# Attention block on 8 cores: more dummy matmuls and an early table load at the start, another order of the first mix, and the last tile in two pieces

## The edit

At the start there are 28 dummy matmuls in place of 10. ScalarE issues the read of the norm vectors, which was in SyncE's queue, and then runs an exponential on one column. The first mix no longer makes one task after the other: it takes k = 0 of both tasks and then k = 1 of both. At the end, the second tile of the last half image is made in two pieces of 256 columns, the last of them in a bank of `ps_scores`; each piece has its own residual and store. The read of x for the last half image is issued one step sooner, ahead of the store of the half image before it.

```diff
-WARM = 10
+WARM = 28
@@ sync
-            sp.dma_start(norm_vectors[:].rearrange("p k t -> p (k t)"), norms).then_inc(vectors_loaded, DMA_INC)
...
+                if last_chunk == 0 and done == HALF_IMAGES - 1:
+                    load_again(done)
                 if last_chunk == 0 and done >= 1:
                     store(done - 1)
-                if last_chunk == 1 and 0 <= done < HALF_IMAGES:
+                if last_chunk == 1 and 0 <= done < HALF_IMAGES - 1:
                     load_again(done)
...
-            for t in range(CT):
-                sp.wait_ge(y_ready, CT * half + t + 1)
-                sp.dma_start(out_half[half // HALVES, half % HALVES, :, t], y[:, half % 2, t]
+            for n, (t, cols, _) in enumerate(LAST_PIECES):
+                sp.wait_ge(y_ready, CT * half + n + 1)
+                sp.dma_start(out_half[half // HALVES, half % HALVES, :, t, cols], y[:, half % 2, t, cols]
                              ).then_inc(stored[half % 2], DMA_INC)
@@ scalar
+            act.dma_start(norm_vectors[:].rearrange("p k t -> p (k t)"), norms).then_inc(vectors_loaded, DMA_INC)
+            act.wait_ge(half_ready, 1)
+            nc.scalar.activation(table_warm[:], minus_half[:], ACT.Exp).then_inc(table_loaded, 1)
             act.wait_ge(mixw_done, 1)
             nc.scalar.mul(mixw_hi[:], ps_fold[:, 0], SCALE).then_inc(fold_hi, 1)
@@ vector
+            def last_residual():
+                half = HALF_IMAGES - 1
+                dve.wait_ge(again_loaded[half % 2], DMA_INC * (half // 2 + 1))
+                for n, (t, cols, bank) in enumerate(LAST_PIECES):
+                    dve.wait_ge(last_piece_done, n + 1)
+                    here = y[:, half % 2, t, cols]
+                    nc.vector.scalar_tensor_tensor(here, bank, out_b[:, t:t + 1], here,
+                                                   ALU.add, ALU.add).then_inc(y_ready, 1)
@@ tensor
+        LAST_PIECES = [(0, slice(0, BANK), ps_out[:, 0]),
+                       (1, slice(0, BANK // 2), ps_out[:, 1, 0:BANK // 2]),
+                       (1, slice(BANK // 2, BANK), ps_scores[:, 1, 0:BANK // 2])]
...
+            def first_mix():
+                for k in range(CT):
+                    pe.wait_ge(first_ready, k + 1)
+                    for task in PROLOGUE:
+                        chans = slice(task[2] * P, (task[2] + 1) * P)
+                        last = split_product(bank_of(task), (mixw_hi[:, k, chans], mixw_lo[:, k, chans]),
+                                             (h_hi[:, 0, k, 0:BANK], h_lo[:, 0, k, 0:BANK]), k == 0, k == CT - 1)
+                        if k == CT - 1:
+                            last.then_inc(task_done, 1)
...
-            for task in PROLOGUE:
-                run_task(task)
+            first_mix()
...
-                for t in range(CT):
+                for t, cols, bank in LAST_PIECES:
                     for m in range(KB):
-                        last = chunk_product(out_banks(half)[:, t], half, m, t)
-                    last.then_inc(last_tile_done, 1)
+                        last = chunk_product(bank, half, m, t, cols)
+                    last.then_inc(last_piece_done, 1)
```

More of the change, by code:

```diff
@@ L123, in attention_block @@
         y = sb("y", [P, HALVES, CT, BANK])
+        table_warm = sb("table_warm", [P, 1])
         x_second = y[:].rearrange("p h t n -> p (h t n)").rearrange("p (t n) -> p t n", t=CT)
@@ L161, in attention_block @@
         gain_ready = sem("gain_ready")
+        table_loaded = sem("table_loaded")
         centred = sem("centred")
@@ L182, in attention_block @@
         pv_done = sem("pv_done")
-        last_tile_done = sem("last_tile_done")
+        last_piece_done = sem("last_piece_done")
         y_ready = sem("y_ready")
@@ L317, in _ @@
                 done, last_chunk = divmod(g - PV_LAG, QB)
+                if last_chunk == 0 and done == HALF_IMAGES - 1:
+                    load_again(done)
                 if last_chunk == 0 and done >= 1:
                     store(done - 1)
-                if last_chunk == 1 and 0 <= done < HALF_IMAGES:
+                if last_chunk == 1 and 0 <= done < HALF_IMAGES - 1:
                     load_again(done)
             half = HALF_IMAGES - 1
-            for t in range(CT):
-                sp.wait_ge(y_ready, CT * half + t + 1)
-                sp.dma_start(out_half[half // HALVES, half % HALVES, :, t], y[:, half % 2, t]
+            for n, (t, cols, _) in enumerate(LAST_PIECES):
+                sp.wait_ge(y_ready, CT * half + n + 1)
+                sp.dma_start(out_half[half // HALVES, half % HALVES, :, t, cols], y[:, half % 2, t, cols]
                              ).then_inc(stored[half % 2], DMA_INC)
             sp.wait_ge(stored[0], DMA_INC * B)
-            sp.wait_ge(stored[1], DMA_INC * (B - 1 + CT))
+            sp.wait_ge(stored[1], DMA_INC * (B - 1 + len(LAST_PIECES)))
         @block.scalar
@@ L501, in flip @@
                                     probs[:, g % 2].rearrange("p (d n) -> p d n", d=QUARTERS)).then_inc(flip_ready, 1)
+            def last_residual():
[6 more added lines that the diff above has]
+                                                   ALU.add, ALU.add).then_inc(y_ready, 1)
             def residual(half):
-                last = half == HALF_IMAGES - 1
                 dve.wait_ge(again_loaded[half % 2], DMA_INC * (half // 2 + 1))
-                if not last:
-                    dve.wait_ge(pv_done, half + 1)
+                dve.wait_ge(pv_done, half + 1)
                 for t in range(CT):
-                    if last:
-                        dve.wait_ge(last_tile_done, t + 1)
                     nc.vector.scalar_tensor_tensor(y[:, half % 2, t], out_banks(half)[:, t],
@@ L575, in _ @@
                     drain_tasks(g)
-            residual(HALF_IMAGES - 1)
+            last_residual()
         @block.tensor
@@ L598, in run_task @@
                     for k in range(CT):
-                        if b == half == 0:
-                            pe.wait_ge(first_ready, k + 1)
                         last = split_product(bank, (mixw_hi[:, k, chans], mixw_lo[:, k, chans]),
@@ L631, in scores, with chunk_product @@
                 last.then_inc(scores_done, 1)
-            def chunk_product(dst, half, m, t):
+            def chunk_product(dst, half, m, t, cols=slice(0, BANK)):
                 chans = slice(t * P, (t + 1) * P)
@@ L636, in chunk_product @@
                 return split_product(dst, (val_hi[:, at, m % 2, chans], val_lo[:, at, m % 2, chans]),
-                                     (pT_hi[:, half % HALVES, m], pT_lo[:, half % HALVES, m]), m == 0, m == KB - 1)
+                                     (pT_hi[:, half % HALVES, m, cols], pT_lo[:, half % HALVES, m, cols]),
+                                     m == 0, m == KB - 1)
             def values_chunk(half, quarter):
```

## What the kernel has to compute

```python
def ref(x, norm_w, norm_b, qkv_w, proj_w, proj_b):        # x: 32 x 256 x 32 x 32
    h = group_norm(x, norm_w, norm_b)
    qkv = jnp.einsum('oc,bchw->bohw', qkv_w, h)
    q, k, v = jnp.split(qkv, 3, axis=1)
    ...
    attn = jnp.einsum('bnc,bcm->bnm', q, k) * C ** (-0.5)
    attn = jax.nn.softmax(attn, axis=-1)
    out = jnp.einsum('bnm,bmc->bnc', attn, v)
    out = out.transpose(0, 2, 1).reshape(B, C, H, W)
    proj = jnp.einsum('oc,bchw->bohw', proj_w, out) + proj_b[None, :, None, None]
    return x + proj
```

## Where the time went without the edit

| what | value |
|---|---|
| time, median of 2 runs | 251.98 us (251.89 to 252.07) |
| the profiled execution: time, span | 251.63 us, 250.1 us |
| spans of the 8 cores | 248.1 to 250.1 us |
| TensorE, VectorE, ScalarE busy | 94%, 71%, 52% |
| granted TensorE clock, 0 to 9 us | 1.00 |
| granted TensorE clock, 9.5 to 16 us | 0.50 |
| granted TensorE clock, 16.5 to 26 us | 1.00 |
| weight loads of the split products of the scores | 188 ns each |
| matmuls of 256 columns in the value tasks, start to start | 0.12 us |
| issue to landing, first weights | 7.3 us |
| x read for the last half image, issued 237.68 | landed 5.3 us later |

### Its profile

The page is one execution under the profiler, slowest core; times in us unless marked ns, Lnnn a source line. Parts: engine busy times, 40 slices in busy tenths (PEclk is TensorE's granted clock), DMA queues, the critical chain, the costliest instruction groups (busy, mean ns, idle before and its releaser), DMA issues.

```text
span 250.1 us, 3447 instructions; the slowest of 8 cores (248.1 to 250.1 us)
## 1 busy us (share of the span) xinstructions
PE 236.0 (94%) x1092; PEld 194.0 (78%) x1092; DVE 178.2 (71%) x251; ACT 131.2 (52%) x173; POOL 11.7 (5%) x13
## 2 busy tenths in 40 slices
PE   7388999988999999999999999999999999999794
PEld 6266788766888888888888888888888888888583
DVE  2468788999788875979787875979556855587411
ACT  0044477987656526574556626674455645662100
POOL 0000004910000000000000000000000000000000
PEclk9779999999999999999999999999999999999999
DMA  5910007487554319861664229260765275548352
GB/s 145 296 62 1 0 3 168 85 244 178 114 139 63 107 21 236 234 144 41 139 201 79 89 38 237 63 148 20 156 183 111 58 155 183 96 116 224 70 168 84
DMA packets 16785, 30.63 MB, mean 122 GB/s; under 512 B 1664, under 2 KB 3712, under 8 KB 16768
## 3 DMA queue, kind: packets, MB, share of 16 engines
q1 hardware_dynamic: 16768, 30.42, 48.8%
HBM read 9.44 MB, written 4.19 MB: 55 GB/s over the span
## 4 chain that ended last, share of the span: by engine, by line
PE 70%; issue 8%; DVE 8%; ACT 5%; DMA 5%; SPq 1%; DVEq 0%; ACTq 0%
PE ps_out L585 10%; PE ps_out L583 10%; PE ps_out L584 10%; PE ps_scores L583 9%; PE ps_scores L584 9%; PE ps_scores L585 9%; PE ps_task L585 4%; PE ps_task L584 4%; PE ps_task L583 4%; DMA flipped<-qkv_w 3%; DMA moved<-flipped 2%; DVE neg_max L479 2%; ACT probs L381 2%; PE ps_scores L670 2%; ACT pT_hi L353 1%
## 5 line engine op out<-in xcount | busy, mean ns | idle before, releaser
L381 ACT ACTIVATE probs<-ps_scores,neg_max 128x1024 f32<-128x1024 f32 x32 | 35.7, 1115 | 48.7 <-DVE neg_max L479 48.6
L479 DVE TENSOR_REDUCE neg_max<-ps_scores 128x1 f32<-128x1024 f32 x32 | 39.1, 1221 | 29.7 <-PE ps_scores L585 29.7
L583 PE MATMUL ps_scores<-h_hi,mix_hi 128*128 128x512 f32 x128 | 50.5, 394 | 1.8 <-DVE mix_lo L468 1.7
L388 ACT ACTIVATE probs<-probs,row_inv 128x1024 f32<-128x1024 f32 x32 | 36.9, 1154 | 28.4 <-DVE row_inv L484 28.4
L584 PE MATMUL ps_scores<-h_lo,mix_hi 128*128 128x512 f32 x128 | 50.3, 393 | 0.0
L585 PE MATMUL ps_scores<-h_hi,mix_lo 128*128 128x512 f32 x128 | 50.0, 391 | 0.0
L583 PE MATMUL ps_out<-pT_hi,val_hi 128*128 128x512 f32 x112 | 44.3, 395 | 1.3 <-DVE pT_lo L474 1.3
L585 PE MATMUL ps_out<-pT_hi,val_lo 128*128 128x512 f32 x112 | 44.5, 397 | 0.0
L584 PE MATMUL ps_out<-pT_lo,val_hi 128*128 128x512 f32 x112 | 44.1, 394 | 0.0
L474 DVE TENSOR_TENSOR pT_lo<-moved,pT_hi 128x1024 fp32r<-128x1024 f32 x32 | 38.6, 1210 | 4.3 <-ACT pT_hi L353 4.3
L500 DVE STREAM_TRANSPOSE flipped<-probs 128x1024 f32<-128x1024 f32 x32 | 39.5, 1235 | 0.8 <-ACT probs L388 0.8
(11 more groups left out here) (60 smaller groups left out, 252.2 us busy)
## 6 DMA issues: line engine op xcount, KB each, us to landing
moved<-flipped SPq DMA_DIRECT2D x60, 256.0 KB, 4.4
y<-x SPq DMA_DIRECT2D x8, 512.0 KB, 7.0
out<-y SPq DMA_DIRECT2D x7, 512.0 KB, 5.9
x_sb<-x SPq DMA_DIRECT2D x2, 1024.0 KB, 7.1
x_sb<-x SPq DMA_DIRECT2D x4, 256.0 KB, 4.9
y<-x SPq DMA_DIRECT2D x1, 1024.0 KB, 10.6
moved<-flipped SPq DMA_DIRECT2D x8, 128.0 KB, 2.7
flipped<-qkv_w SPq DMA_DIRECT2D x1, 512.0 KB, 7.3
```

The lines of the kernel that those rows point to most:

```text
L381: nc.scalar.activation(probs[:, s].rearrange("p (d j a) -> p d j a", d=QUARTERS, a=Q), by_quarter, ACT.Exp, bias=neg_max[:, s:s + 1], accu ...
L388: nc.scalar.mul(probs[:, s], probs[:, s], row_inv[:, s:s + 1]).then_inc(scaled, 1)
L479: nc.vector.tensor_reduce(neg_max[:, g % 2:g % 2 + 1], ps_scores[:, g % 2], AX_X, ALU.max, negate=True).then_inc(max_ready, 1)
L583: nc.tensor.matmul(dst, w_hi, m_hi, start=start, stop=False)
```

## Expected

The prediction took only the two ends of the span to change, the 230 us between (TensorE busy 94% of the span) merely shifting: 252.0 - 2.0 - 0.4 = 249.6 us, between 248.7 and 250.8.

## Measured

The edit saved 1.2% of the run time.

The changed kernel takes 248.73 us (median of 7 runs) against 251.93 us (6 runs): the ratio is 0.9877, with an interval of 0.986 to 0.9893, so 3.1 us less (2.7 to 3.5). The forecast was 249.6 us, 2.4 less.

A forecast was written before the change was run, and what follows sets the result against it.

The forecast's parts named there:

- 2.0 us at the start: Start of the span: first scores come about 2.0 us sooner, taken off 252.0 us.
- 0.4 us at the end: Tail: the last residual on 256 columns and its half-size store save 0.4 us in all.
- the dummies run at the lower clock at first: Start, TensorE: the ten dummies ran at the lower level, weight loads 333 ns against 188 ns in the steady stage.
- the clock rises near 7 us: Start, TensorE: if so, a dummy costs some 0.23 us instead of 0.46, and the weight product about 1.9 instead of 3.75.
- 28 of them then last until the weights land: Start, TensorE: the 28 dummies end near 10.5 us, as the weights land.
- ScalarE's table load of 1.28 us leaves the path: Start, ScalarE: with the table already loaded, mixing weights are ready near 12.9 us instead of 16.05.
- VectorE's centring caps the gain: Start, VectorE: centring ends at 13.95 us, so of 3.2 us only 2.2 reach the first mix.
- three VectorE pieces of 0.7 us: Start, VectorE: these follow the centring, so the first mix starts near 15.4 us.
- the lead of the first mix would shrink from 2.2 to 2.0 us: Start: mix 2.2 us sooner, scores about 2.0, as ScalarE still makes the second half of h first.
- the last residual and its store would save 0.4 us on half the columns: Tail: residual about 0.4 us on 256 columns instead of 0.75 on 512, store half as large; 0.4 us in all.
- narrow matmuls cost TensorE nothing: Tail, TensorE: narrow matmuls follow each other every 0.12 us, so splitting the tile costs no time.
- The earlier x read frees only the first tile, which isn't last.: Tail: issuing the last half image's x read sooner was given no gain in the sum.

## Review

### Why the prediction was right, and where it was wrong

The forecast was 249.6 us (range 248.7 to 250.8), made of 2.0 us at the start and 0.4 us at the end. The measured 248.73 us lies at the low edge of the range: the gain is 3.1 us by the ratio, nearly a third more than forecast. The start gave the 2.0 us that were forecast (2.3 by the mean spans, which are averages over all cores); the 0.7 us that the forecast lacks are in the tail, for which it had 0.4 us with nothing in it for the earlier x read.

The main cause of the gain is the start. The median core starts its first scores at 19.38 us instead of 21.90, because the mixing weights are ready at 13.18 instead of 16.22. With the ten dummies and the late table load put back together, the scores went to 21.65 and the ratio to the kernel before from 0.9877 to 0.9957: 2.0 of the 3.1 us. The second cause is the tail. The other 1.1 us are what the new tail gave with the old start, and with the fast start kept and the old tail alone put back the ratio was 0.9931, a loss of 1.4 us.

- That the dummies run at the lower clock at first, that the clock rises near 7 us, and that 28 of them then last until the weights land: held, but the rise is sooner on most cores. Their pace doubles at 6.3 us on the slowest core and between 4.4 and 7.4 on all eight, they end at 10.2 in the median, the weight product begins at 10.55 and takes 1.97 us instead of 3.75 (forecast 1.9). The Trainium skill, "TensorE: Matmul & The Clock Gate", in "Part 1: The HAM clock gate", has the lower level as the default from which activity releases the engine; the trace agrees (334 ns at first, 192 ns later for the same weight load). That the ten dummies of the kernel before ran wholly at the lower level was read from the slowest core, and on four others it was wrong: their last dummies ran at the upper one, and the product after a wait of 4.4 to 5.3 us at the lower one again. What the 28 add there is that TensorE has work until the weights land.
- That ScalarE's table load of 1.28 us leaves the path, but that VectorE's centring caps the gain: held. With 10 dummies alone put back the scores came 1.23 us later, with the table load alone 0.75 us, with both 2.27 us. The forecast has the first mix behind three VectorE pieces of 0.7 us that follow the centring, which would be 16.05 us; it waits for two of them, and its 15.4 us is right (15.32 in the median). The 3.0 us by which the weights are ready sooner became 2.5 us at the scores.
- That the lead of the first mix would shrink from 2.2 to 2.0 us by the first scores, because ScalarE makes the second half of h in between: wrong, by little. That stretch is a chain of VectorE and ScalarE which starts with the same centring and shifts as a whole: 4.06 us before and 4.06 after. The mix itself began 2.5 us sooner, not 2.2. The new order of the mix had no part in it: in the old order it was again 4.06 us.
- That the last residual and its store would save 0.4 us on half the columns: held. The residual took 0.48 us instead of 0.75, and from the last matmul to the end it is 2.79 us instead of 3.31, so 0.5. That narrow matmuls cost TensorE nothing missed by little: the last tile took 5.91 us in two pieces and 5.76 whole, on every core.
- **The step that failed: "The earlier x read frees only the first tile, which isn't last."** That was read from the slowest core, where the read landed at 243.1 and TensorE ended at 246.8, so 3.7 us of room. On two other cores both residuals already waited for the read, at 245.0 and 245.6. And the room was given by the slow start: the read's landing did not move with TensorE. With the fast start and only the read put back late, the residuals waited for it until 243.6 to 244.8 on all 8 cores, while the last matmuls ended at 243.1 to 244.4; the time was 250.78 us, 1.7 us above the changed kernel. So 1.7 of the 3.1 us would have been lost without the early read, and the sum should have had the price of a collision in it, or the read's move as what avoids it. The measured time is in the forecast range all the same, at its edge: the start, the largest term, was right, and that the missing term was no larger is luck.

Left open: why the late read doesn't move with TensorE. In the kernel before, with the old tail on the fast start, and with the late read alone, TensorE ended at 245.7, 243.0 and 243.5 us (medians of the cores), the read was issued at 237.7, 236.3 and 237.1, and the residuals' wait for it ended at 243.3, 243.1 and 244.1. So the issue moved by 0.6 to 1.3 us where TensorE moved by 2.2 to 2.7, and the read itself took longer: 5.8, 6.2 and 7.0 us from issue to the end of the wait. With the late read alone its issue hangs, on core 1, on the store ahead of it, and that on the x read one half image sooner, which ended VectorE's wait at 235.2. Whether that one is slow for the traffic of all cores at once wasn't tried. The new tail was run with the old start as well (1.1 us faster than the kernel before), but its read and its pieces weren't parted there, nor was the early read tried with two whole tiles.

### What to carry to other kernels

Once a front stage gets shorter, look on every core, not on the slowest alone, at the waits with little room left near the end: here the issue of a read that hung on other transfers moved by 0.6 us where the compute moved by 2.2, and took 1.7 us of the gain back. The Trainium skill, "DMA: Bandwidth & Descriptors", in "Rules for kernel authors", advises issuing a transfer early and waiting on it late; here issuing one read a step sooner, ahead of a store, was worth 1.7 us. For two paths that join, price each cut against the other path: undoing two cuts put the first scores back by 1.2 and 0.75 us singly and by 2.3 together. Fill an engine's wait at the start with work up to the moment its input lands, if the rows show that it would otherwise run that input at the lower clock.

### What was not expected of the hardware

The granted clock in the rows can miss the lower level. On core 3 of the kernel before it reads 1.00 throughout, and yet the weight product took 3.75 us there as on the other cores, with weight loads of 337 ns; the next product on the same core had 190 ns. Two stretches of that core, and line L670 there:

```profile
10.00:12.00 2.00, 1.78 (x4) 1.51 (x5) 1.08 (x5) 0.00 (x0) 0.55 (x1) 1.00 1.04 292
12.00:14.00 2.00, 1.97 (x5) 1.01 (x3) 1.34 (x4) 0.00 (x0) 0.00 (x0) 1.00 0.70 241
```

```profile
L670 PEld LDWEIGHTS ps_scores<-flipped x8: 288/337/337, 10.2 to 12.9; 128*128 128x128 f32 x8
...
L670 PEld LDWEIGHTS ps_scores<-moved,flipped x8: 187/190/190, 15.1 to 16.5; 128*128 128x128 f32 x8
```

The duration of a weight load tells the level more surely than the clock's row. The Trainium skill, "TensorE: Matmul & The Clock Gate", under "Seeing it yourself", warns that these clock events have been unreliable in traces; this core agrees.

The cores also differ by more than the terms that were argued over: VectorE's statistics of the second channel tile began between 7.6 and 9.4 us on the cores of one execution, and the slowest core of the changed kernel (247.7 us, the others 245.4 to 246.8) was the one whose x landed last.
